# Attention of a graph layer in pairs of graphs, with new instruction orders on all engines

**Profiler page.** How to read it: one execution, slowest core, us unless ns; L and a number is a source line. 1 busy time by engine, 2 the same in 40 slices (tenths; PEclk the granted TensorE clock), 3 DMA queues, 4 the chain that set the end, 5 groups by cost and what they waited for, 6 DMA issues and landing times.

```text
span 109.0 us, 2815 instructions; the slowest of 8 cores (106.8 to 109.0 us)
## 1 busy us (share of the span) xinstructions
PE 100.6 (92%) x938; PEld 92.2 (85%) x938; DVE 75.5 (69%) x299; ACT 74.8 (69%) x245; POOL 51.0 (47%) x56
## 2 busy tenths in 40 slices
PE   4976469999999999999999999999999999999990
PEld 4965349998788998777989899889999999999990
DVE  0497189699865896989896979979539866402731
ACT  3167009999987999788984991697643999505910
POOL 2205551969794799396955190407598000000000
PEclk9999976999999999999999999999999999999999
DMA  2889899800000000000000000000002000200202
GB/s 84 250 194 161 244 288 341 163 21 3 6 0 0 0 0 6 3 0 0 9 0 3 0 0 6 0 3 6 0 0 96 0 0 6 96 0 0 96 6 96
DMA packets 5486, 5.96 MB, mean 55 GB/s; under 512 B 608, under 2 KB 5216, under 8 KB 5472
## 3 DMA queue, kind: packets, MB, share of 16 engines
q1 hardware_dynamic: 5056, 5.39, 18.1%
q10 hardware_dynamic: 416, 0.39, 1.3%
HBM read 4.73 MB, written 1.05 MB: 53 GB/s over the span
## 4 chain that ended last, share of the span: by engine, by line
PE 82%; DMA 8%; SPq 3%; DVE 3%; issue 1%
PE bank L1034 21%; PE bank L1053 21%; DMA xs<-in_x 8%; PE bank L972 7%; PE bank L993 7%; PE bank L877 6%; PE bank L905 6%; PE bank L958 5%; PE bank L985 4%; PE bank L911 3%; PE bank L1006 2%; PE bank L895 2%; SPq L242 1%; DVE pw L640 1%; DVE q_sb L622 1%
## 5 line engine op out<-in xcount | busy, mean ns | idle before, releaser
L439 ACT ACTIVATE pw<-pw,min_z 128x128 f32<-128x128 f32 x64 | 24.9, 401 | 5.7 <-DVE min_z L640 5.7
L714 DVE TENSOR_TENSOR h_lo<-h_sb,h_hi 128x256 fp32r<-128x256 f32 x32 | 15.2, 490 | 9.5 <-ACT h_sb L478 9.4
L308 POOL TENSOR_TENSOR pw<-pw,rinv 128x512 f32<-128x512 f32 x16 | 16.6, 1047 | 8.1 <-DVE rinv L648 8.1
L1034 PE MATMUL bank<-n_hi,mlp_hi 128*128 128x256 f32 x64 | 18.4, 288 | 0.0
L1053 PE MATMUL bank<-mlp_hi,h_hi 128*128 128x256 f32 x64 | 18.0, 282 | 0.1
L1034 PE MATMUL bank<-n_lo,mlp_hi 128*128 128x256 f32 x64 | 18.0, 281 | 0.0
L1034 PE MATMUL bank<-n_hi,mlp_lo 128*128 128x256 f32 x64 | 18.0, 281 | 0.0
L1053 PE MATMUL bank<-mlp_lo,h_hi 128*128 128x256 f32 x64 | 17.9, 279 | 0.0
L1053 PE MATMUL bank<-mlp_hi,h_lo 128*128 128x256 f32 x64 | 17.9, 279 | 0.0
L640 DVE CUSTOM_DVE_ANT_0 pw<-bank,mask_add 128x128 f32<-128x128 f32 x64 | 14.6, 285 | 2.9 <-PE bank L958 2.3
L322 POOL TENSOR_TENSOR mlp_lo<-mlp_raw,mlp_hi 128x512 fp32r<-128x512 f32 x8 | 10.4, 1300 | 8.6 <-DVE mlp_hi L669 8.6
(11 more groups left out here) (80 smaller groups left out, 237.0 us busy)
## 6 DMA issues: line engine op xcount, KB each, us to landing
mlp_raw<-in_w SPq DMA_DIRECT2D x2, 1024.0 KB, 12.1
xs<-in_x SPq DMA_DIRECT2D x3, 256.0 KB, 8.5
out<-xs SPq DMA_DIRECT2D x3, 256.0 KB, 2.2
qkv_raw<-in_wk ACTq DMA_DIRECT2D x1, 256.0 KB, 4.5
qkv_raw<-in_wq SPq DMA_DIRECT2D x1, 256.0 KB, 5.3
qkv_raw<-in_wv SPq DMA_DIRECT2D x1, 256.0 KB, 6.7
wo_sb<-in_wo SPq DMA_DIRECT2D x1, 256.0 KB, 9.6
out<-xs SPq DMA_DIRECT2D x2, 128.0 KB, 1.7
```

Of the source, the lines that this page charges most:

```text
L308: nc.gpsimd.tensor_tensor(pw[:, u, hs, :], pw[:, u, hs, :], rinv[:, u, hs].unsqueeze(2).to_broadcast([P, HPT, S]), ALU.mult).then_inc(p_do ...
L439: nc.scalar.activation(pw[:, u, h, :], pw[:, u, h, :], ACT.Exp, bias=min_z[:, u, h:h + 1], scale=-1.0, accum_out=sums[:, u, h:h + 1]).then ...
L714: nc.vector.tensor_tensor(h_lo[:, n % HB, :], h_sb[:, n % 2, :], h_hi[:, n % HB, :].bitcast(FP32), ALU.subtract).then_inc(h_lo_done, 1)
L1034: mm = nc.tensor.matmul(up_ps(i, f), a[:, k, outs], b[:, i % 2, k, :], start=(n == 0), stop=(n == len(terms) - 1))
```

**Starting point.**

| quantity | value |
|---|---|
| time, median of 3 runs | 111.65 us (111.6 to 111.77) |
| profiled execution: span of the slowest core | 109.0 us |
| spans of the eight cores | 106.8 to 109.0 us |
| busy: TensorE / VectorE / ScalarE / GpSimd | 100.6 / 75.5 / 74.8 / 51.0 us |
| chain of waits, by engine | TensorE 82%, DMA 8%, VectorE 3% |

**Reference program.**

```python
nx = _layernorm(x, ln1_g, ln1_b)
q = (nx @ Wq + bq).reshape(B, S, HEADS, HEAD_DIM)   # B=64, S=128, HEADS=8, HEAD_DIM=32
k = (nx @ Wk + bk).reshape(B, S, HEADS, HEAD_DIM)
v = (nx @ Wv + bv).reshape(B, S, HEADS, HEAD_DIM)
scores = jnp.einsum('bqhd,bkhd->bhqk', q, k) / np.sqrt(HEAD_DIM)
scores = jnp.where(adj_mask[:, None, :, :], scores, NEG)
attn = jax.nn.softmax(scores, axis=-1)
out = jnp.einsum('bhqk,bkhd->bqhd', attn, v).reshape(B, S, H)
x = x + out @ Wo + bo
nx = _layernorm(x, ln2_g, ln2_b)
mlp = jax.nn.gelu(nx @ W1 + b1, approximate=False) @ W2 + b2   # D_FF = 1024
return x + mlp
```

**Patch.** Scores, value-heads, output projection and residual are issued for a pair of graphs instead of one. The scores of a pair fill their four banks whole, and one wait covers both graphs. Value-heads of a pair fill bank 1 whole, ScalarE copies them out in one instruction, and the output projection of the pair then fills the same bank. VectorE adds the residual of a pair in one instruction. The order of calls of all four engines is new, at the start (first query copies, second pair's normalisation, statistics of the third pair, value weights' lower half, a warm-up of two matmuls), in the middle and in the MLP. The arithmetic is unchanged.

```diff
@@ -133,9 +133,9 @@
...
-        o_ps = bank[1][:, 0:H].rearrange("p (k q) -> p k q", k=KT)
-        wo_ps = bank[1][:, H:2 * H]
-        s_ps = [bank[2 + j][:, 0:KT * S].rearrange("p (k t) -> p k t", k=KT) for j in range(HPT)]
+        o_ps = bank[1][:, :].rearrange("p (b k q) -> p b k q", b=2, k=KT)
+        wo_ps = bank[1][:, :].rearrange("p (b c) -> p b c", b=2)
+        s_ps = [bank[2 + j][:, :].rearrange("p (b k t) -> p b k t", b=2, k=KT) for j in range(HPT)]
...
@@ -341,51 +341,51 @@
             inv_std(0)
             weights_lo(Q, slice(1, 2))
             masks(0)
-            weights_lo(V, slice(0, 2))
             inv_std(1)
-            inv_std(2)
             masks(1)
             masks(2)
             masks(3)
+            weights_lo(V, slice(0, 2))
+            inv_std(2)
             lower_half(1)
             add_out_bias(0)
             normalise(0, 0)
             normalise(0, 1)
-            inv_std(3)
             lower_half(2)
             normalise(1, 0)
+            mlp_lower(0)
             normalise(1, 1)
+            inv_std(3)
             normalise(2, 0)
-            mlp_lower(0)
+            add_out_bias(1)
             normalise(2, 1)
-            add_out_bias(1)
+            normalise(3, 0)
             lower_half(3)
+            add_out_bias(2)
+            normalise(3, 1)
+            normalise(4, 0)
+            inv_std2(0)
+            normalise(4, 1)
             mlp_lower(1)
-            normalise(3, 0)
-            normalise(3, 1)
-            inv_std2(0)
-            normalise(4, 0)
             mlp_lower(2)
-            normalise(4, 1)
+            mlp_lower(3)
             normalise(5, 0)
-            mlp_lower(3)
             normalise(5, 1)
+            normalise(6, 0)
+            add_mlp_bias(0)
+            mlp_lower(4)
             inv_std2(1)
-            add_out_bias(2)
-            add_out_bias(3)
-            normalise(6, 0)
             normalise(6, 1)
+            add_mlp_bias(1)
             normalise(7, 0)
             normalise(7, 1)
+            add_out_bias(3)
+            mlp_lower(5)
             inv_std2(2)
-            mlp_lower(4)
-            mlp_lower(5)
+            add_mlp_bias(2)
             mlp_lower(6)
+            mlp_lower(7)
             inv_std2(3)
-            mlp_lower(7)
-            add_mlp_bias(0)
-            add_mlp_bias(1)
-            add_mlp_bias(2)
             add_mlp_bias(3)
 
...
@@ -443,14 +443,12 @@
             def weights_out(g):
                 act.wait_ge(pt_mm, 2 * g + 1)
                 if g > 1:
-                    act.wait_ge(pv_mm, g - 1)
+                    act.wait_ge(pv_mm, g // 2)
                 nc.scalar.activation(pT[:, g % 2, 0:HPT, :], pt_ps, ACT.Copy).then_inc(pt_first, 1)
 
-            def heads_out(g):
-                act.wait_ge(pv_mm, g + 1)
-                if g > 1:
-                    act.wait_ge(wo_mm, g - 1)
-                nc.scalar.activation(oT[:, g % 2, :, :], o_ps, ACT.Copy).then_inc(o_out, 1)
+            def heads_out(i):
+                act.wait_ge(pv_mm, i + 1)
+                nc.scalar.activation(oT[:, :, :, :], o_ps, ACT.Copy).then_inc(o_out, 1)
...
@@ -482,72 +480,68 @@
             first_upper()
             first_transposed_out()
             weights_hi(Q)
+            weights_hi(V)
             keys_out(0, [0])
-            weights_hi(V)
             keys_out(0, [1])
+            transposed_out(1)
             exps(0, 0, 1)
-            transposed_out(1)
             exps(0, 1, 8)
+            keys_out(1)
             exps(1, 0, 2)
-            keys_out(1)
             exps(1, 2, 4)
+            transposed_out(2)
             queries_out(1)
-            transposed_out(2)
             weights_out(0)
             exps(1, 4, 8)
             exps(2, 0, 7)
             weights_out(1)
-            heads_out(0)
             exps(2, 7, 8)
+            keys_out(2)
+            queries_out(2)
             exps(3, 0, 1)
-            queries_out(2)
             exps(3, 1, 3)
-            keys_out(2)
-            heads_out(1)
+            exps(3, 3, 8)
             transposed_out(3)
             weights_out(2)
-            exps(3, 3, 8)
+            heads_out(0)
             exps(4, 0, 6)
+            exps(4, 6, 8)
+            weights_out(3)
             keys_out(3)
-            weights_out(3)
-            exps(4, 6, 8)
-            heads_out(2)
+            queries_out(3)
             exps(5, 0, 3)
-            queries_out(3)
             exps(5, 3, 4)
+            n2_out(0)
             weights_out(4)
+            heads_out(1)
             exps(5, 4, 5)
-            heads_out(3)
             exps(5, 5, 8)
             exps(6, 0, 1)
-            n2_out(0)
-            heads_out(4)
             exps(6, 1, 2)
+            exps(6, 2, 8)
             weights_out(5)
-            exps(6, 2, 8)
-            exps(7, 0, 7)
-            heads_out(5)
             weights_out(6)
             n2_out(1)
+            heads_out(2)
+            exps(7, 0, 7)
             exps(7, 7, 8)
             nc.scalar.activation(early[:, 1:2], ident[:, 0:1], ACT.Gelu)
+            weights_out(7)
             gelu(0, 0)
             gelu(0, 1)
-            heads_out(6)
-            weights_out(7)
             gelu(0, 2)
+            heads_out(3)
+            n2_out(2)
...
@@ -634,11 +628,11 @@
                 dve.wait_ge(mask_done, g // 2 + 1)
                 if g >= NB:
                     dve.wait_ge(pt_mm, 2 * (g - NB) + k + 1)
-                dve.wait_ge(s_mm, g + 1)
+                dve.wait_ge(s_mm, g // 2 + 1)
                 for j in range(HPT):
                     h = HPT * k + j
                     nc.vector.tensor_tensor_reduce(
-                        out=pw[:, u, h, :], in0=s_ps[j][:, k, :], in1=mask_add[:, g, :],
+                        out=pw[:, u, h, :], in0=s_ps[j][:, g % 2, k, :], in1=mask_add[:, g, :],
                         scale=-SCALE, scalar=3e38, op0=ALU.add, op1=ALU.min,
                         accum_out=min_z[:, u, h:h + 1]).then_inc(z_done, 1)
 
@@ -650,13 +644,14 @@
             def weights_out(g):
                 dve.wait_ge(pt_mm, 2 * g + 2)
                 if g > 1:
-                    dve.wait_ge(pv_mm, g - 1)
+                    dve.wait_ge(pv_mm, g // 2)
                 nc.vector.tensor_copy(pT[:, g % 2, HPT:HEADS, :], pt_ps).then_inc(pt_second, 1)
 
-            def residual(g):
-                dve.wait_ge(wo_mm, g + 1)
-                dve.wait_ge(xb_done, g // 2 + 1)
-                nc.vector.tensor_tensor(xs[:, g, :], wo_ps, xs[:, g, :], ALU.add).then_inc(x1_done, 1)
+            def residual(i):
+                dve.wait_ge(wo_mm, i + 1)
+                dve.wait_ge(xb_done, i + 1)
+                gs = slice(2 * i, 2 * i + 2)
+                nc.vector.tensor_tensor(xs[:, gs, :], wo_ps, xs[:, gs, :], ALU.add).then_inc(x1_done, 1)
 
             def weights_lo(n, k):
...
@@ -729,125 +724,121 @@
             first_halves()
             first_lower(0)
             first_lower(1)
+            weights_lo(Q, 0)
             pair_stats(1)
             variances(1)
-            weights_lo(Q, 0)
+            first_query_out(0)
+            pair_norm(1)
+            first_query_out(1)
             pair_stats(2)
-            first_query_out(0)
             variances(2)
-            first_query_out(1)
-            pair_norm(1)
             scores_out(0, 0)
+            upper_half(1)
             scores_out(0, 1)
+            scores_out(1, 0)
+            scores_out(1, 1)
             pair_norm(2)
-            upper_half(1)
-            scores_out(1, 0)
             reciprocals(0, 0)
+            reciprocals(0, 1)
             values_out(0)
-            scores_out(1, 1)
+            mlp_upper(0)
             pair_stats(3)
-            reciprocals(0, 1)
+            upper_half(2)
+            mlp_upper(1)
+            values_out(1)
             reciprocals(1, 0)
             variances(3)
-            upper_half(2)
-            mlp_upper(0)
-            values_out(1)
             scores_out(2, 0)
             weights_out(0)
             reciprocals(1, 1)
             scores_out(2, 1)
+            scores_out(3, 0)
+            reciprocals(2, 0)
+            mlp_upper(2)
+            weights_out(1)
+            scores_out(3, 1)
             pair_norm(3)
-            reciprocals(2, 0)
-            mlp_upper(1)
-            scores_out(3, 0)
             reciprocals(2, 1)
-            weights_out(1)
+            mlp_upper(3)
+            reciprocals(3, 0)
+            mlp_upper(4)
+            reciprocals(3, 1)
+            values_out(2)
+            upper_half(3)
+            mlp_upper(5)
+            scores_out(4, 0)
+            weights_out(2)
+            scores_out(4, 1)
             residual(0)
-            scores_out(3, 1)
-            upper_half(3)
+            reciprocals(4, 0)
             stats_2(0)
-            values_out(2)
-            scores_out(4, 0)
-            reciprocals(3, 0)
-            residual(1)
-            reciprocals(3, 1)
-            scores_out(4, 1)
```

(237 more changed lines are left out.)

**Effect.** Faster: a run takes 3.7% less time than it did.

The changed kernel takes 107.99 us (107.75 to 108.25), the kernel before, run beside it, 111.71 us; the ratio is 0.9628, with a 95% interval from 0.9574 to 0.9682. That is 3.7 us by the medians and 4.2 us by the ratio, where 2.2 us were forecast.

The account below looks back on a forecast made before the run. TensorE was taken to bound the kernel from 19.8 us to the end. The terms -1.9 (start), -0.5 (clock), -0.4 (switches) and +0.6 (handovers) sum to -2.2 us on 111.65 us: 109.4 us forecast, between 107.9 and 111.0.

Parts of the forecast that it names:

- The switches are worth 0.4 us: Middle and end, TensorE: four of eight joints of transposes behind value-heads vanish (0.59 against 0.44 us), with scores' joints about 0.4 us.
- 1.9 us of the wait for the query columns: Start: TensorE idles 2.33 us as first query copies queue behind the third pair's statistics; 1.9 us of it counted as gained.
- 0.5 us from the low clock: 15 to 18 us, TensorE granted 0.51 of its clock: twelve matmuls lose 0.7 us; slowest core gains about 0.5 us.
- 0.6 us for coarser handovers: Loss allowed for pairs: scores await both graphs' copies, value-heads both graphs' weights, heads and projection share one bank; 0.6 us.
- The forecast of faster: Whole kernel: the changed kernel is faster, chance 0.88, against 0.04 for the same and 0.08 for slower.
- the mechanism of the start: Start: query copies and second pair's normalisation go ahead of third pair's statistics, cutting TensorE's idle 2.33 us by 1.9 us.

**Why the forecast had the right direction and too small a size.**

**What makes the kernel 3.7 us faster.** Two causes. First, TensorE, which is full from about 20 us on, spends less time on the same matmuls when groups of a kind are issued for two graphs at once, with fewer switches between kinds: its own time, without waits, falls from 100.05 to 97.08 us in the median of the eight cores. With TensorE's order alone changed so that 11 paired groups are issued in halves again, the kernel took 111.96 us, where the changed kernel takes 107.92 us on another chip, and TensorE's own time was 100.3 us again, on cores with full clock. Second, the new start makes late cores rarer (cores on which TensorE waits at the start, for a late load of x above all, and then runs at a low clock), and the time is that of the slowest core. Over the executions of the kernel before 56 of 208 cores had a granted clock below 0.99, with the new start 8 of 64 without pairs and 3 of 64 with them; with the old order at the start of VectorE and GpSimd put back into the changed kernel 24 of 80 had, and it took 111.91 us, its slowest core spanning 110.1 us. The new start without pairs took 110.32 us, where the kernel before took 112.56.

**"The switches are worth 0.4 us": the step that failed.** The prediction priced switches by the transposes alone, at 0.59 us right behind value-heads and 0.44 us elsewhere, and let four such joints vanish. Four times 0.15 us are already 0.6 us and not 0.4; by TensorE's lists only three vanish (value-heads are followed by transposes five times before, twice now), and behind scores transposes took 0.59 us as well. The larger miss is that a paired group saves a switch of its own. In the chains 16 matmuls of scores take 0.66 us and 32 take 1.10, value-heads 0.57 and 1.01, less than twice as much. The output projection takes 0.87 us for one graph and 1.73 to 1.82 for two by the same view, so it hardly shows a saving of its own, while counted from start to start it would save 0.37 us in each of four pairs: which group gets a joint's time is a matter of where one cuts. The whole is not: TensorE's own time fell by 2.36 us on core 1, the lowest of the kernel before, and by 3.0 us in the median of the cores, six to seven times what was put. The Trainium skill's page "TensorEngine Tiling (Array Packing)", under "Key Properties", says that a change of the tiling mode drains TensorE. Scores use 32 rows and value-heads 32 columns, and their groups show such a cost, so the trace agrees. But the output projection uses all rows and columns, as do the transposes and up matmuls around it, and with it alone split TensorE's own time, from the first transposes of the weights on, grew by 0.6 us, so a drain by tiling mode can't be the only cost here.

**"1.9 us of the wait for the query columns": right on a late core.** The slowest core before waited 2.57 us for its two query copies, as its third pair of x took 8.54 us to land. No core of the changed kernel waits for them. On its slowest core x took 9.69 us, and TensorE waited 0.54 us for the upper half of the second pair's x instead, so about 2.0 us are saved there. On a quiet core the copies had cost only 0.7 us. All its waits at the start together fell by 1.86 us, but 0.77 of that was the wait for the first normalised x, which comes ahead of all that the change moves on VectorE and took from nothing to 1.3 us on the cores of both kernels: that part is luck. The new VectorE and GpSimd order, tried without pairs, brought the slowest core down and not the typical one.

**"0.5 us from the low clock": too small.** Comparing one group of twelve matmuls at both clocks saw 0.7 us. Over the whole execution, TensorE's own time on the late core was 100.85 us against 99.42 on a quiet one, 1.4 us, and in the changed kernel with the old start on VectorE and GpSimd it was 99.74 against 97.06, 2.7 us, after a stretch in which TensorE was busy 1.38 of 3 us and the grant then fell to 0.63 and 0.50, the level of 1.2 GHz. The prediction also subtracted from a measured time of 111.65 us by rows of one execution whose slowest core spanned 109.0 us. Times are 1.7 to 1.8 us above the span of the slowest core wherever both are known, so the measured ones stand for some 109.9 us (an estimate): that execution understated the tail.

**"0.6 us for coarser handovers": too small as well.** The changed kernel waits 2.04 us in the middle for transposed weights, 1.0 at the first pair's value-heads alone; the kernel before waits nowhere there. This loss hid part of the larger gain. That TensorE needs both graphs' weights for a pair explains the wait of the value-heads: with the groups issued in halves it was gone (TensorE waited 1.4 us for ScalarE's copy of the heads there). Before one of the others VectorE lost 1.96 us on two instructions that ran beside GpSimd's; whether these waits would go with another order was not tried.

**Smaller points.** TensorE's slices before are full from the seventh on, and not from the ninth. The forecast of faster and the mechanism of the start came true; the total fell short because the gain on TensorE was put at a sixth or less of its size.

**Left open.** The two effects don't simply add. On one chip the start alone gave 2.2 us of 4.6; on another the pairs with the old start gave 0.2. With them the typical core was at 106.6 us, 1.3 us above the changed kernel's, so its orders seem to depend on the new start; part of this can be the mixture itself, as TensorE kept its new order at the start, and cores waited 0.3 to 1.4 us for the second pair's normalised x. Issuing the groups in halves is likewise not the kernel before: its typical core, at 109.4 us, is 2.5 us slower than before's. The orders of ScalarE, GpSimd and VectorE in the middle were not changed by themselves in any run, and what in a switch costs the time is not shown.

**What to carry to other kernels.**

On a full engine, price the switches before calling a reorder free: compare a short and a long group of the same kind, and check the result on the engine's whole own time, since the share of one kind depends on whether groups are cut at their starts or at their ends. For a kernel timed by its slowest core, read the cores one by one: what a late load makes wait in an engine's fixed list is paid by some of them (about one core in four here), with the low clock behind it, and it can eat a gain that the other cores have. Work that doesn't need the late load goes ahead of the work that does.

**What the runs showed of the hardware.**

Two things I had not expected. The first is the size of a switch with the clock full and nothing to wait for: issuing 11 groups in halves cost 3.2 us of TensorE's time on one core, and 3.0 us on all eight from the first transposes of the weights on, about 0.3 us for each extra pair of joints. Splitting only the four output projections cost 0.6 us, half as much for each.

The second is in the changed kernel's middle. VectorE splits n2 while GpSimd splits MLP weights (start us, us, engine, line, operation), at 44 us and, for the next pair, at 58 us with GpSimd idle:

```profile
43.99 2.69 POOL L322 TENSOR_TENSOR mlp_lo<-mlp_raw,mlp_hi 128x512 fp32r<-128x512 f32 x2
44.12 1.42 DVE L693 CAST n_hi<-n_sb 128x512 fp32r<-128x512 f32 x1
45.58 1.65 DVE L695 TENSOR_TENSOR n_lo<-n_sb,n_hi 128x512 fp32r<-128x512 f32 x1
...
57.89 0.42 DVE L693 CAST n_hi<-n_sb 128x512 fp32r<-128x512 f32 x1
58.35 0.69 DVE L695 TENSOR_TENSOR n_lo<-n_sb,n_hi 128x512 fp32r<-128x512 f32 x1
```

The same cast took 1.42 us beside GpSimd's subtraction and 0.42 us without one, the subtraction behind it 1.65 and 0.69 us: 1.96 us more on VectorE. GpSimd's two took 2.69 us, hardly more than twice the 1.29 us of one alone. Right behind, ScalarE waited 0.34 us for VectorE, and TensorE 0.5 us for its copy of transposed weights at 49.79 us. Over the kernel, VectorE's casts of n2 went from 423 to 672 ns on average and those of the MLP weights from 414 to 597 ns, while the splits of h went from 490 to 458. So the two engines' work from SBUF to SBUF meets more often in some places of the new orders, and perhaps less in others. The Trainium skill, "SBUF — State Buffer", section "SBUF: two separate sides", says that GpSimd shares a pair of ports with certain instructions of VectorE, those with two SBUF inputs among them, and that whichever starts first holds it to its end while the other waits. These rows fit that, though they can't tell a full wait from a slower run: the cast ended (45.54 us) 0.3 us after GpSimd's second instruction had begun (45.22 us), and VectorE's subtraction 0.55 us after that one's end.
